# Order of the last down products and the engine that makes the low part of the sixth hidden slice

## The edit

For block LAST alone, a new function down_last takes the place of down. The four matmuls of a slice now run as high part of tile one, high part of tile two, low part of tile one, low part of tile two, where before both parts of tile one came first. The wait is divided too: the two high products wait for the count of h_hi_second_done, which ScalarE raises, and the two low products for that of the low part. For slice 5 VectorE makes the low part (low_part, with a semaphore low_by_dve) right behind its hidden product of that slice, and GpSimd skips it. The slices stay in order 0 to 5, and the number of matmuls stays 24.

```diff
--- before.py
+++ after.py
@@ -41,6 +41,7 @@
 PV_LAG = 2
 PAIRED = {0, 3, 4}
 NARROW = 2
+LO_ON_DVE = {5}
 HEAD_ROUNDS = [(g, 0, 4) for g in range(4)] + [(g, 4, 4) for g in range(3)] + [(3, 6, 2), (3, 4, 2)]
 LATE = [(start - 4) // 2 for _, start, _ in HEAD_ROUNDS[-2:]]
 
@@ -532,6 +533,7 @@
         h_hi_second_done = sem("h_hi_second_done")
         scaled_ident_set = sem("scaled_ident_set")
         h_split = sem("h_split")
+        low_by_dve = sem("low_by_dve")
         out_ready = [[sem(f"out_ready{c}{b}") for b in range(2)] for c in range(NCH)]
 
         def group_of(n):
@@ -802,6 +804,8 @@
             def split_half(c, b, hc):
                 k = unit_count[c, b, hc]
                 cols, kept = slice(b * CH // 2, (b + 1) * CH // 2), h_sb[k % 3][:, 0:CH // 2]
+                if (c, b) == LAST and hc in LO_ON_DVE:
+                    return
                 if (c, b) == LAST:
                     pool.wait_ge(h_hi_second_done, hc + 1)
                 else:
@@ -1197,6 +1201,13 @@
                                          in1=factor[k % 2][:, 0:width], op0=ALU.mult, op1=ALU.mult
                                          ).then_inc(free_of(step), 1)
 
+            def low_part(hc):
+                k, b = unit_count[1, LAST[1], hc], LAST[1]
+                cols = slice(b * CH // 2, (b + 1) * CH // 2)
+                dve.wait_ge(h_hi_second_done, hc + 1)
+                dve.tensor_tensor(h_lo_second[:, hc, cols], h_sb[k % 3][:, 0:CH // 2], h_hi_second[:, hc, cols],
+                                  ALU.subtract).then_inc(low_by_dve, 1)
+
             def add_ffn(c, b):
                 step = ("dn", c, b)
                 wait_ready(dve, step, b)
@@ -1228,6 +1239,8 @@
                     hidden(*step[1:])
                 elif step[0] == "hw":
                     hidden_half(*step[1:])
+                    if step[1:3] == LAST and step[3] in LO_ON_DVE:
+                        low_part(step[3])
                 elif step[0] == "dn" and step[3] == HC - 1:
                     add_ffn(*step[1:3])
                 elif step[0] in ("l1", "l2") and (step[1:] == LAST or step in SCALE_ON_DVE):
@@ -1513,6 +1526,20 @@
                 if hc == HC - 1:
                     last.then_inc(ready_of(step), uses(step))
 
+            def down_last(hc):
+                step, b = ("dn", *LAST), LAST[1]
+                pe.wait_ge(h_hi_second_done, hc + 1)
+                for part in (h_hi_second, h_lo_second):
+                    if part is h_lo_second and hc in LO_ON_DVE:
+                        pe.wait_ge(low_by_dve, sorted(LO_ON_DVE).index(hc) + 1)
+                    elif part is h_lo_second:
+                        pe.wait_ge(h_split, unit_count[1, b, hc] + 1)
+                    for t in (2 * b, 2 * b + 1):
+                        last = pe.matmul(tile_of(step, t), part[:, hc, tile_cols(t)], wdown[:, hc, :], start=False,
+                                         stop=hc == HC - 1 and part is h_lo_second, skip_group_check=True)
+                if hc == HC - 1:
+                    last.then_inc(ready_of(step), uses(step))
+
             for step in order:
                 if step[0] == "qk":
                     queries_or_keys(*step[1:])
@@ -1540,6 +1567,8 @@
                     gate_and_up(*step[1:])
                 elif step[0] == "dx":
                     add_x1(*step[1:])
+                elif step[:3] == ("dn", *LAST):
+                    down_last(step[3])
                 elif step[0] == "dn":
                     down(*step[1:])
 
```

## The program it belongs to

```python
x = L0_attn_x
x = _layernorm(x + _L0_attn_ref(x, L0_attn_W_qkv, L0_attn_W_proj), axis=-1)
x = _layernorm(x + _L0_ffn_ref(x, L0_ffn_w_gate, L0_ffn_w_up, L0_ffn_w_down), axis=-1)

def _L0_ffn_ref(x, w_gate, w_up, w_down):
    # weights are int32 in -127..127, scaled by 1/127
    gate = jnp.einsum('bsd,hd->bsh', x, wg)
    up = jnp.einsum('bsd,hd->bsh', x, wu)
    h = jax.nn.silu(gate) * up
    return jnp.einsum('bsh,dh->bsd', h, wd)
```

## Where the time went without the edit

| what | value |
| --- | --- |
| time, median of 3 runs | 193.42 us (193.3 to 193.94) |
| profiled execution: its own time | 193.53 us |
| its span on the slowest core (core 1) | 191.8 us (cores: 190.4 to 191.8) |
| granted TensorE clock, mean of each core | 0.988 to 0.994 |
| PE busy | 172.6 us (90%) |
| DVE busy | 141.4 us (74%) |
| ACT busy | 106.9 us (56%) |
| POOL busy | 81.8 us (43%) |
| L1510, first weight load to the end of the last matmul, block LAST | 182.21 to 185.84 us |

### One profiled run, no edit

How to read it: one execution, slowest core, us unless ns; L and a number is a source line. 1 busy time by engine, 2 the same in 40 slices (tenths; PEclk the granted TensorE clock), 3 DMA queues, 4 the chain that set the end, 5 groups by cost and what they waited for, 6 DMA issues and landing times.

```text
span 191.8 us, 4000 instructions; the slowest of 8 cores (190.4 to 191.8 us)
## 1 busy us (share of the span) xinstructions
PE 172.6 (90%) x1518; PEld 80.4 (42%) x1518; DVE 141.4 (74%) x223; ACT 106.9 (56%) x224; POOL 81.8 (43%) x145
## 2 busy tenths in 40 slices
PE   7599889997999989898998999999999999989960
PEld 2253256454432333352224242323243455777840
DVE  3247368798999999989999969585691057794752
ACT  3006622318687475925769676988778656144520
POOL 7600071441553531206591126454817523289751
PEclk9999999999999999999999999999999999999997
DMA  3950346754243003002910000000000001000111
GB/s 86 256 200 4 90 140 188 273 173 146 96 109 118 3 0 109 6 0 34 181 36 0 5 0 2 5 0 0 1 3 1 3 0 55 3 0 2 58 55 55
DMA packets 8254, 11.98 MB, mean 62 GB/s; under 512 B 812, under 2 KB 5676, under 8 KB 8108
## 3 DMA queue, kind: packets, MB, share of 16 engines
q1 hardware_dynamic: 7804, 10.55, 17.5%
q0 software_dynamic: 432, 1.18, 3.6%
HBM read 8.65 MB, written 4.19 MB: 67 GB/s over the span
## 4 chain that ended last, share of the span: by engine, by line
PE 59%; DVE 20%; issue 5%; POOL 5%; DMA 4%; ACT 4%; DVEq 0%; POOLq 0%; SPq 0%; ACTq 0%
PE ps L1410 14%; DVE row_max L1081 11%; PE ps L1267 8%; PE ps L1342 6%; PE ps L1465 6%; PE ps L1390 6%; DMA x_t<-in_x_t 4%; PE ps L1510 4%; POOL all_parts L817 3%; ACT probs L925 3%; PE ps L1429 3%; PE ps L1383 3%; DVE row_max L1077 3%; PE ps L1348 3%; PE ps L1314 2%
## 5 line engine op out<-in xcount | busy, mean ns | idle before, releaser
L1081 DVE TENSOR_REDUCE row_max<-ps 128x2 f32<-128x1024 f32 (+1 forms) x64 | 71.3, 1151 | 11.8 <-PE ps L1348 6.5
L925 ACT ACTIVATE probs<-ps 128x512 f32<-128x512 f32 (+1 forms) x104 | 51.6, 571 | 15.6 <-PE ps L1390 15.1
L1410 PE MATMUL ps<-probs,v_ones 128*32 128x512 f32 (+3 forms) x432 | 41.8, 462 | 0.4 <-DVE o_turned L1099 0.2
L1342 PE MATMUL ps<-stack 64*128 64x512 f16 (+3 forms) x192 | 33.9, 328 | 3.1 <-DVE row_max L1081 1.4
L921 ACT ACTIVATE probs<-ps 128x512 f32<-128x512 f32 (+1 forms) x56 | 26.5, 526 | 14.1 <-PE ps L1383 13.9
L755 POOL TENSOR_SCALAR_AFFINE_SELECT probs<-probs 128x512 f32<-128x512 f32 x32 | 20.3, 638 | 31.3 <-ACT probs L925 25.4
L1390 PE MATMUL ps<-stack 64*128 64x512 f16 (+1 forms) x104 | 26.3, 368 | 3.3 <-ACT probs L925 2.6
L1342 PEld LDWEIGHTS ps<-stack 64*128 64x128 f16 x192 | 9.8, 93 | 20.5 <-DVE row_max L1081 9.4
L1348 PE MATMUL ps<-above_parts,ident_parts 64*128 64x128 bf16 x256 | 17.7, 216 | 0.0
L1267 PE MATMUL ps<-x_t,wqkv 128*128 128x512 f32 x32 | 15.7, 608 | 2.1 <-DMA x_t<-in_x_t 2.0
L1077 DVE TENSOR_REDUCE row_max<-ps 128x4 f32<-128x1024 f32 (+1 forms) x16 | 15.2, 952 | 3.0 <-PE ps L1348 2.8
(11 more groups left out here) (129 smaller groups left out, 256.0 us busy)
## 6 DMA issues: line engine op xcount, KB each, us to landing
stack<-qk_rows SPq DMA_DIRECT2D x12, 256.0 KB, 3.6
qk_rows<-all_parts SPq DMA_DIRECT2D x9, 256.0 KB
x_rows<-in_x_rows SPq DMA_DIRECT2D x1, 1024.0 KB, 8.2
out_x<-x_t SPq DMA_DIRECT2D x4, 256.0 KB, 2.5
qk_rows<-spare_rows SPq DMA_DIRECT2D x3, 256.0 KB
wqkv<-in_w_qkv SPq DMA_DIRECT2D x1, 512.0 KB, 5.3
x_t<-in_x_t SPq DMA_DIRECT2D x1, 512.0 KB, 7.8
x_t<-in_x_t SPq DMA_DIRECT2D x2, 256.0 KB, 8.0
```

The source lines that it names most:

```text
L925: act.activation(tile[:, j, 0:w], ps[:, 4 + use % BANKS, 0:w], ACT.Exp, scale=scale_of_exp).then_inc(exp_done, 1)
L1081: dve.tensor_reduce(maxima[:, half, :, p, column], banks[:, :, 0:w], AX.X, ALU.max).then_inc(free_of(step), 2)
L1342: last_of_bank.append(pe.matmul(ps[:, pair_bank(step, i), c0:c0 + w], stack[g][rows, c, Q, p, tile_cols(qt % TILES)], stack[g][rows, half, ...
L1410: last = pe.matmul(ps[32 * j:32 * j + 32, O_BANK, c0:c0 + w * P], v_ones[:, kt, g * HG + j, :], probs[slot_count[n, s] % RING][:, j, 0:w * ...
```

## Timing with the edit

The kernel needs nearly the same time, 0.34% less.

The changed kernel took 193.13 us (median of 12 runs) against 193.55 us of the kernel before (12 runs beside it). The ratio is 0.9966, 95% interval 0.9949 to 0.9982: faster by 0.34%, or about 0.66 us, with bounds of 0.35 and 0.99 us. The medians themselves lie 0.42 us apart. The forecast was 193.0 us in a range of 192.6 to 193.45. One run of the changed kernel was disturbed (214.77 us) and is left out of the ratio.

A forecast was written before the change was run, and what follows sets the result against it. The prediction took the end as one chain through GpSimd's low parts to the last matmul. That matmul ending at 185.41 instead of 185.84 us takes 0.43 us off 193.42, giving 193.0 us, range 192.6 to 193.45.

The forecast's parts named there:

- the gain is how much earlier the last matmul ends: End of kernel: nothing after the last matmul gets shorter; it ends at 185.41 instead of 185.84 us, gain 0.43 us.
- both parts at once: Last down products: GpSimd's slice 4 at 184.52 us is the last wait; six matmuls follow, from 184.59 to 185.41.
- slice 4's low part, in order, holds the rest: Last down products: high products of slices 3 and 4 start earlier, but slice 4's low part holds the rest; no more gain.
- VectorE's subtraction: Low part of slice 5: starts at 184.13 plus 0.07 us hand-over, done at 184.6, before its turn at 185.03.
- The other side: Rival, last block: VectorE and GpSimd hold each other up; six matmuls run to 186.1, kernel 193.7 us; no separate chance.

## Looking back

### Why the prediction was right, and which size was off

**The cause.** The kernel got faster because the last wait of TensorE ends earlier. It waited for GpSimd's second low part (slice 5, done at 185.16 us), and now waits for the first (slice 4, done at 184.53), as VectorE makes the second beside it; behind that release stand six matmuls instead of four, which the new order keeps from being eight. From the start of ScalarE's rounding of slice 4 to the start of the last statistics it took 2.48 us before and 2.07 us with the change, within 0.01 us on every core, and 2.07 again in a second set of runs. The prediction had said that the gain is how much earlier the last matmul ends, and put it at 0.43 us; it measured 0.41.

**The two halves.** The prediction summed both parts at once: the last release moves from GpSimd's second low part to its first (0.65 us earlier), and six matmuls stand behind it instead of four (0.22 us more). Each part alone confirms this. With the new order alone, GpSimd's second low part is still the last release but two matmuls follow it instead of four, and the stretch was 2.27 us (ratio 0.9990). With VectorE's part alone, GpSimd's first low part is the last release but eight matmuls follow it, and the stretch was 2.29 us (ratio 0.9989). That is 0.21 and 0.19 us, and they add up to the gain. Neither whole-kernel ratio is clear of 1 by itself; the halves are shown by the stretch, and the ratios agree with it.

**What is in order behind the release.** The prediction said that slice 4's low part, in order, holds the rest. When the two high products of slice 5 were also moved ahead of it, the stretch fell to 1.92 us and the kernel took 192.94 us. The last wait was then one for VectorE.

**The size that was off.** The prediction put VectorE's subtraction at 0.42 us, from an operation of the same width, and its end at 184.6 us. It took 0.66 us and ended at 184.81. The 0.42 was right for VectorE alone: made a second time, with GpSimd idle, the same operation took 426 ns. What the sum left out is that it begins while GpSimd subtracts slice 4's low part, and gets longer by it. That cost nothing here, because TensorE turns to that part only at about 185.0 us; the slack shrank from about 0.4 to 0.2 us. It did cost where the high products of slice 5 went first: two matmuls less behind GpSimd's release should give 0.22 us, and gave 0.15.

**The other side.** The strongest way to no gain was that VectorE and GpSimd hold each other up, with GpSimd's low part ending at 185.2. Half of it took place: VectorE was held by 0.23 us (660 against 426 ns), and GpSimd, which had started first, was not (0.67 us, as in the kernel before). So no low part ended at 185.2, and the loss of this rival did not come.

How it is held can be estimated from rows. A subtraction of 512 columns, with one operand in PSUM, took 692 ns in the kernel before, and the one of 256 columns 426. If both go at one rate, 256 columns take 266 ns and the rest, about 0.16 us, is start-up. GpSimd ended at 184.53, and 184.53 + 0.27 = 184.80, while VectorE ended at 184.81. That fits a VectorE that starts up beside GpSimd and then waits for its end; this is argued and not shown, as the overlap was the same 0.38 us in every run, and a VectorE slowed to about 0.4 of its rate during the overlap would end at the same time (0.38 x 0.4 + 0.28 = 0.43). The Trainium skill, page SBUF — State Buffer, sections SBUF: two separate sides and Who interferes with whom, says that a VectorE instruction with two SBUF inputs contends with a GpSimd instruction that reads SBUF, and that whichever starts first keeps the shared port pair for its whole length. The traces agree in that only the later engine got longer. They agree in the kind of operand too: in the kernel before, VectorE's product of slice 4, with one operand in PSUM, ran from 182.94 to 183.36 us inside a GpSimd subtraction (182.84 to 183.56) and took its usual 0.42 us. VectorE lost 0.23 us and not the whole 0.38 us of overlap; by the estimate above the difference is its start-up, which fell into the wait.

**The whole kernel.** The predicted 193.0 us is near the 193.13 and 193.15 us of the two sets, which both lie in its range of 192.6 to 193.45. The prediction gave 0.63 to a change within 0.3% and 0.30 to a gain above it. The first set leaves it open, with a ratio of 0.9966 (0.9949 to 0.9982); the second puts the gain below 0.3%, with 0.9984 (0.9972 to 0.9995). The 0.41 us of the stretch is 0.21%, and the medians of the kernels lie 0.42 and 0.46 us apart in the two sets. The 0.34% of the first ratio did not repeat. The spans of the two profiled cores differ by 0.8 us, but 0.37 us of that is no work of the engines: it lies in the last output store, which landed after 2.1 us instead of 2.5, and one core of the kernel before had 2.0 as well.

### What to carry to other kernels

At the end of a kernel, ask of each accumulation which input arrives last, and count what stands in order behind that release: products whose inputs are there already belong ahead of it, here 0.11 us for each matmul. Divide one wait into one for each input when the inputs come from different engines at different times, as here, where the high part of slice 4 was there 0.7 us ahead of its low part. Work given to an idle engine is priced by what its neighbour does in that moment, not by its time alone.

### What the runs showed of the hardware

A VectorE subtraction of two SBUF operands, 128x256, took 426 ns alone (one run) and 0.66 to 0.67 us when it began 0.29 us into a GpSimd subtraction of 0.67 us; the GpSimd one was not longer for it. Cores that do the same work reached the last block up to 1.8 us apart in one execution (ScalarE's rounding of slice 4 started between 181.56 and 183.38 us in the profile of the changed kernel). The core that reached it last did so at 183.20 to 183.63 us in the seven profiles. That spread is as large as the gain of 0.41 us, which read as 0.34% in one set of runs and as 0.16% in another, but as 0.41 us from rounding to statistics in every profile of the two kernels; that the spread is the reason is likely, and not shown.
